# A two-layer cross-attention kernel: inputs by batch, weights in parts on ScalarE's queue, double-buffered split parts, and a new operation order

## What was changed

The tokens of batches 2 to 7 and the rows of x are loaded one batch at a time, each after the one before has landed, and stand between the writes and reads of the stacks on SyncE's queue. The weights behind the first projections, and the long bias vectors, move to ScalarE's queue, the two MLP weights in halves. The tile of q and k parts of layer 0 (`qkp`) becomes two, so that a batch's rounding waits for the write of the batch two before. The residual bias is added batch by batch on GpSimd. The order of operations is new on all engines; a few waits on DVE are added for it.

```diff
-        qkp = sb("qkp", [P, 3, QK], BF16)
+        qkp = [sb(f"qkp{i}", [P, 3, QK], BF16) for i in range(2)]
...
             def loaded(b):
-                pe.wait_ge(S["in_xc1" if b == 1 else "in_xc2" if b == 2 else "in_xc"], 32)
+                if b == 1:
+                    pe.wait_ge(S["in_xc1"], 32)
+                else:
+                    pe.wait_ge(S["in_xc"], 32 * (b - 1))
...
-                    pe.wait_ge(S["in_w2"], 48)
+                    pe.wait_ge(S["in_wcp"], 16)
...
                 if b == 0 and h == 0:
-                    pe.wait_ge(S["in_w2"], 48)
+                    pe.wait_ge(S["in_wfc"], 32)
...
+                if b == 0:
+                    pe.wait_ge(S["in_wpj"], 32)
                 tokens_out(fill(VR, "down", b)[:, 0:D], hT, w_pj).then_inc(S["v_full"], 1)
...
             def opening():
-                qk(0); vv(0); k1(0); vv(1); qk(1); k1(1)
+                qk(0); k1(0); qk(1); vv(0); k1(1); vv(1)
...
-                max0(0, 0); max0(0, 1); max0(0, 2); max0(0, 3); qk(2); max0(0, 4); max0(0, 5); max0(0, 6); max0(0, 7); k1(2)
-                neg0(0); qk(3); max0(1, 0); max0(1, 1); max0(1, 2); max0(1, 3); max0(1, 4); exp0(0, 0); exp0(0, 1); exp0(0, 2)
-                exp0(0, 3); exp0(0, 4); max0(1, 5); exp0(0, 5); max0(1, 6); exp0(0, 6); max0(1, 7); exp0(0, 7); k1(3); neg0(1)
...
+                max0(0, 0); max0(0, 1); max0(0, 2); max0(0, 3); max0(0, 4); max0(0, 5); max0(0, 6); max0(0, 7); qk(2); neg0(0)
+                k1(2); max0(1, 0); max0(1, 1); max0(1, 2); max0(1, 3); max0(1, 4); max0(1, 5); max0(1, 6); max0(1, 7)
+                exp0(0, 0); exp0(0, 1); exp0(0, 2); exp0(0, 3); exp0(0, 4); k1(3); exp0(0, 5); exp0(0, 6); exp0(0, 7); neg0(1)
+                qk(3); sums0(0); vv(2); turn0(0); flip0(0); max0(2, 0); max0(2, 1); max0(2, 2); out0(0); exp0(1, 0); max0(2, 3)
...
-            def load_tokens():
-                sp.dma_start(xTs[:, 2], xT[2]).then_inc(S["in_xc2"], 16)
-                sp.dma_start(cTs[:, 2], cT[2]).then_inc(S["in_xc2"], 16)
-
-            def load_rows():
-                sp.dma_start(res[:, 0], x[0]).then_inc(S["in_r0"], 16)
-                sp.dma_start(vec[:, VB:], vecs[VB:].partition_broadcast(P)).then_inc(S["in_vec"], 16)
-                sp.dma_start(w_o[:], wo).then_inc(S["in_wo"], 16)
-                sp.dma_start(w_q1[:], wq1).then_inc(S["in_wq1"], 16)
-
-            def load_rest():
-                sp.dma_start(xTs[:, 3:NB], xT[3:NB].rearrange("b p c t -> p b c t")).then_inc(S["in_xc"], 16)
-                sp.dma_start(cTs[:, 3:NB], cT[3:NB].rearrange("b p c t -> p b c t")).then_inc(S["in_xc"], 16)
-                sp.dma_start(res[:, 1:NB], x[1:NB].rearrange("b t d -> t b d")).then_inc(S["in_r"], 16)
-
-            def load_last():
-                for dst, src in ((w_cp, wcp), (w_fc, wfc), (w_pj, wpj)):
-                    sp.dma_start(dst[:], src).then_inc(S["in_w2"], 16)
-
-            load_bias(); load_tokens(); dk1_write(0); load_rows(); k1_stack(0); dk1_write(1); load_rest(); k1_stack(1)
-            load_last(); dq0_write(2); dk0_write(2); dk1_write(2); q0_stack(2); m0_rows(1); k0_stack(2); k1_stack(2)
...
+            def tokens(b):
+                if b >= 3:
+                    sp.wait_ge(S["in_xc"], 32 * (b - 2))
+                sp.dma_start(xTs[:, b], xT[b]).then_inc(S["in_xc"], 16)
+                sp.dma_start(cTs[:, b], cT[b]).then_inc(S["in_xc"], 16)
+
+            def rows_in(b):
+                if b >= 1:
+                    sp.wait_ge(S["in_r"], 16 * b)
+                sp.dma_start(res[:, b], x[b]).then_inc(S["in_r"], 16)
+
+            load_bias(); dk1_write(0); k1_stack(0); tokens(2); rows_in(0); dk1_write(1); k1_stack(1); tokens(3); dk0_write(2)
+            dq0_write(2); rows_in(1); dk1_write(2); k0_stack(2); q0_stack(2); m0_rows(1); k1_stack(2); rows_in(2); tokens(4)
+            dk0_write(3); dq0_write(3); dk1_write(3); k0_stack(3); q0_stack(3); k1_stack(3); rows_in(3); m0_rows(2); tokens(5)
+            dk0_write(4); dq0_write(4); dk1_write(4); dq1_write(0); k0_stack(4); q0_stack(4); m0_rows(3); q1_stack(0)
...
-            zero_pads(0); clear_values(0); one_values(0); clear_values(1); one_values(1); zero_pads(1); v_out(0); qk_rest(0)
-            k1_out(0); qk_low(0); v_out(1); abs_max(); k1_out(1); set_flag(); clear_values(2); one_values(2); clear_values(3)
-            one_values(3); top0(0, 0); top0(0, 1); top0(0, 2); top0(0, 3); top0(0, 4); top0(0, 5); top0(0, 6); top0(0, 7)
...
+            zero_pads(0); clear_values(0); one_values(0); clear_values(1); one_values(1); zero_pads(1); qk_rest(0); qk_low(0)
+            k1_out(0); v_out(0); abs_max(); qk_rest(1); k1_out(1); v_out(1); qk_low(1); set_flag(); clear_values(2)
+            one_values(2); clear_values(3); one_values(3); top0(0, 0); top0(0, 1); top0(0, 2); top0(0, 3); top0(0, 4)
+            top0(0, 5); top0(0, 6); top0(0, 7); split0(0); k1_out(2); top0(1, 0); top0(1, 1); top0(1, 2); top0(1, 3); top0(1, 4)
...
+            def load_vectors():
+                act.dma_start(vec[:, VB:], vecs[VB:].partition_broadcast(P)).then_inc(S["in_vec"], 16)
+
+            def load_out0():
+                act.dma_start(w_o[:], wo).then_inc(S["in_wo"], 16)
+
+            def load_query1():
+                act.dma_start(w_q1[:], wq1).then_inc(S["in_wq1"], 16)
+
+            def load_out1():
+                act.dma_start(w_cp[:], wcp).then_inc(S["in_wcp"], 16)
+
+            def load_up(c):
+                act.dma_start(w_fc[:, c], wfc[:, c]).then_inc(S["in_wfc"], 16)
+
+            def load_down(a_):
+                act.dma_start(w_pj[:, a_ * TH:(a_ + 1) * TH], wpj[:, a_ * TH:(a_ + 1) * TH]).then_inc(S["in_wpj"], 16)
 
...
             def qk_high(b):
                 act.wait_ge(S["a_free"], AR.count("qk", b))
-                if b >= 1:
-                    act.wait_ge(S["dq0_w"], 32 * b)
-                    act.wait_ge(S["dk0_w"], 16 * b)
-                a(qkp[:, 0], qk32[:], ACT.Copy).then_inc(S["qk_hi"], 1)
+                if b >= 2:
+                    act.wait_ge(S["dq0_w"], 32 * (b - 1))
+                    act.wait_ge(S["dk0_w"], 16 * (b - 1))
+                a(qkp[b % 2][:, 0], qk32[:], ACT.Copy).then_inc(S["qk_hi"], 1)
...
-            qk_out(0); qk_high(0); qk_middle(0); k1_high(0); dk0_write(0); dq0_write(0); k1_middle(0); qk_out(1); k0_stack(0)
-            q0_stack(0); qk_high(1); k1_high(1); qk_middle(1); k1_middle(1); dq0_write(1); dk0_write(1); qk_out(2); q0_stack(1)
-            k0_stack(1); qk_high(2); k1_high(2); m0_rows(0); qk_middle(2); k1_middle(2); qk_out(3); prob_0(0, 0); prob_0(0, 1)
...
+            qk_out(0); qk_high(0); qk_middle(0); dk0_write(0); dq0_write(0); k1_high(0); qk_out(1); k1_middle(0); qk_high(1)
+            k0_stack(0); q0_stack(0); qk_middle(1); k1_high(1); dk0_write(1); dq0_write(1); k1_middle(1); k0_stack(1)
+            q0_stack(1); qk_out(2); load_out0(); qk_high(2); m0_rows(0); qk_middle(2); load_vectors(); k1_high(2); k1_middle(2)
+            prob_0(0, 0); prob_0(0, 1); prob_0(0, 2); prob_0(0, 3); prob_0(0, 4); prob_0(0, 5); prob_0(0, 6); prob_0(0, 7)
+            load_query1(); qk_out(3); qk_high(3); k1_high(3); sums0_out(0); qk_middle(3); k1_middle(3); at0_turned(0)
+            prob_0(1, 0); prob_0(1, 1); prob_0(1, 2); prob_0(1, 3); prob_0(1, 4); prob_0(1, 5); prob_0(1, 6); prob_0(1, 7)
...
-            def bias_x0():
-                pool.wait_ge(S["in_r0"], 16)
-                pool.wait_ge(S["in_vec"], 16)
-                g.tensor_tensor(res[:, 0], res[:, 0], vslice("bo"), ALU.add).then_inc(S["xb_ok"], 1)
-
-            def bias_x():
-                pool.wait_ge(S["in_r"], 16)
-                g.tensor_tensor(res[:, 1:NB], res[:, 1:NB], vslice("bo").unsqueeze(1).broadcast_to([P, NB - 1, D]),
-                                ALU.add).then_inc(S["xb_ok"], 1)
+            def x_bias(b):
+                if b == 0:
+                    pool.wait_ge(S["in_vec"], 16)
+                pool.wait_ge(S["in_r"], 16 * (b + 1))
+                g.tensor_tensor(res[:, b], res[:, b], vslice("bo"), ALU.add).then_inc(S["xb_ok"], 1)
...
-            scale_biases(); key_bias(); one_rows(0); one_rows(2); k1_rest(0); k1_low(0); qk_rest(1); k1_rest(1); qk_low(1)
-            k1_low(1); bias_x0(); one_rows(1); one_rows(3); one_rows(4); one_rows(5); clamp_mask(); qk_rest(2); k1_rest(2)
-            bias_x(); qk_low(2); k1_low(2); qk_rest(3); k1_rest(3); qk_low(3); k1_low(3); power0(0); qk_rest(4); x1_bias(0)
...
+            scale_biases(); one_rows(0); one_rows(1); one_rows(2); one_rows(3); one_rows(4); one_rows(5); key_bias(); k1_rest(0)
+            k1_low(0); clamp_mask(); k1_rest(1); k1_low(1); qk_rest(2); qk_low(2); k1_rest(2); k1_low(2); x_bias(0); x_bias(1)
+            qk_rest(3); k1_rest(3); qk_low(3); k1_low(3); x_bias(2); power0(0); x1_bias(0); power1(0); qk_rest(4); qk_low(4)
...
```

(99 more changed lines are left out.)

116 lines of the change are left out of this document (17 added, 99 removed).

## The program it belongs to

```python
# layer 0
q = hidden_state @ Wq + bq;  k = encoder_hidden_state @ Wk + bk;  v = encoder_hidden_state @ Wv + bv
scores = jnp.einsum('bkgld,bksd->bkgls', q, k) * scale + encoder_attention_mask[:, :, None, :, :]
out = jnp.einsum('bkgls,bksd->bkgld', jax.nn.softmax(scores, axis=-1), v)
x = out.transpose(0, 3, 1, 2, 4).reshape(b, l, H) @ Wo + bo + hidden_state
x = (x - mu) * jax.lax.rsqrt(var + EPS) * gamma + beta
# layer 1
q = (layer_norm(x, ln1_w, ln1_b) @ q_w + q_b)...; k, v = (ctx @ k_w + k_b)..., (ctx @ v_w + v_b)...
attn = jax.nn.softmax(jnp.where(mask, q k^T * scale, mask_value), axis=-1)
hidden = (attn @ v) @ cproj_w + cproj_b + x
y = jax.nn.gelu(layer_norm(hidden, ln2_w, ln2_b) @ fc_w + fc_b, approximate=True) @ proj_w + proj_b
return hidden + y
```

## The kernel as it stood

| | before |
|---|---|
| time, median of 3 runs | 284.92 us (284.08 to 286.0) |
| profiled execution | 284.1 us, span 282.3 us |
| busy: PE, PEld | 215.7 us (76%), 172.5 us (61%) |
| busy: DVE, ACT, POOL | 148.7, 138.9, 73.4 us |
| DMA | 25.64 MB, mean 91 GB/s |
| tokens of one batch (128 KB), issue to landing | median 2.9 us (x), 3.5 us (context) |
| tokens of batches 3 to 7 (640 KB) | 9.2 us (x), 15.9 us (context) |

### Its profile

One profiled execution on the slowest core, in us unless ns is written; L12 is line 12 of the kernel. 1 busy time (PEld: TensorE's weight loads), 2 busy tenths in 40 slices (PEclk: granted clock), 3 DMA queues, 4 the chain that ended last, 5 costly groups with the idle time before them and its releaser, 6 DMA issues. The chain is left out here.

```text
span 282.3 us, 5198 instructions
## 1 busy us (share of the span) xinstructions
PE 215.7 (76%) x1825; PEld 172.5 (61%) x1825; DVE 148.7 (53%) x385; ACT 138.9 (49%) x325; POOL 73.4 (26%) x104
## 2 busy tenths in 40 slices
PE   8702602956959669688989939999999997969975
PEld 7602502816638347366587537778778887868864
DVE  6831800731755779747889749567534643411200
ACT  2230101514642856628649725548976748273330
POOL 1425800704051641604114103103212220010100
PEclk9985855695997999979999997999999999989999
DMA  6668687844444363841723333112204022000000
GB/s 202 177 144 214 122 188 239 263 113 76 114 74 123 76 138 69 136 120 37 117 69 77 96 76 79 45 41 52 60 0 105 2 51 56 4 19 2 19 20 19
DMA packets 33387, 25.64 MB, mean 91 GB/s; under 512 B 24400, under 2 KB 29904, under 8 KB 32720
## 3 DMA queue, kind: packets, MB, share of 16 engines
q1 hardware_dynamic: 30174, 22.93, 34.2%
q10 hardware_dynamic: 3186, 2.37, 3.4%
HBM read 18.82 MB, written 6.16 MB: 89 GB/s over the span
## 5 line engine op out<-in xcount | busy, mean ns | idle before, releaser
L673 DVE TENSOR_REDUCE negm<-VB 128x4 f32<-128x512 f32 x64 | 41.7, 680 | 33.1 <-PE VB L325 33.1
L325 PE MATMUL VB<-KS,QS 96*128 96x128 bf16 x256 | 23.6, 235 | 21.0 <-DMA QS<-dq 11.3
L930 ACT ACTIVATE prob<-AB 128x512 f32<-128x512 f32 x64 | 33.6, 628 | 6.2 <-PE AB L341 6.1
L451 PE MATMUL AB<-yT,w_fc 128*128 128x128 f32 x256 | 33.1, 285 | 4.5 <-ACT prob L936 3.2
L325 PEld LDWEIGHTS VB<-KS,QS 96*128 96x128 bf16 x256 | 19.3, 106 | 26.8 <-DMA QS<-dq 11.5
L451 PEld LDWEIGHTS AB<-yT,w_fc 128*128 128x128 f32 x256 | 31.4, 200 | 5.3 <-ACT prob L936 3.7
L264 PE MATMUL VB<-w_pj,hT 128*128 128x256 f32 x128 | 29.4, 382 | 1.6 <-ACT hT L968 1.6
L968 ACT ACTIVATE hT<-AB,col 128x128 f32<-128x128 f32 x64 | 18.3, 368 | 19.6 <-PE AB L451 19.5
L264 PEld LDWEIGHTS VB<-w_pj,hT 128*128 128x128 f32 x128 | 23.8, 190 | 5.4 <-ACT hT L968 2.4
L680 DVE TENSOR_REDUCE negm<-VB 128x4 f32<-128x512 f32 x32 | 20.5, 683 | 8.9 <-PE VB L396 8.8
L269 PE MATMUL AB<-xTs,w_qk 128*128 128x128 f32 x64 | 12.4, 357 | 14.1 <-DMA cTs<-in_cT 14.1
(11 more groups left out here) (110 smaller groups left out, 413.4 us busy)
## 6 DMA issues: line engine op xcount, KB each, us to landing
QS<-dq SPq DMA_DIRECT2D x14, 192.0 KB, 3.0
QS<-dq SPq DMA_DIRECT2D x14, 128.0 KB, 2.9
dk<-k1p SPq DMA_DIRECT2D x8, 192.0 KB, 5.3
KS<-dk SPq DMA_DIRECT2D x8, 192.0 KB
dq<-q1p SPq DMA_DIRECT2D x8, 192.0 KB, 2.5
dq<-qkp SPq DMA_DIRECT2D x12, 96.0 KB, 2.6
KS<-dk SPq DMA_DIRECT2D x8, 128.0 KB
w_fc<-in_wfc SPq DMA_DIRECT2D x1, 1024.0 KB, 8.9
```

The lines of the kernel that those rows point to most:

```text
L325: last = mm(bank[:, j * P:(j + 1) * P], QS0[b % 2][0:M0, k * G0 + j], KS0[b % 2][0:M0, k], start=j == 0, stop=not masked, skip_group_check ...
L451: last = mm(bank[:, m * P:(m + 1) * P], w_fc[:, c, r * P:(r + 1) * P], yT[:, c], start=m == 0 and c == 0, stop=c == C - 1, skip_group_chec ...
L673: v.tensor_reduce(negm0[:, k * TH:(k + 1) * TH], VR.bank("max0", b, k)[:].rearrange("p (g k) -> p g k", g=TH), AX.X, ALU.max, negate=True) ...
L930: a(prob0[k][:].rearrange("p h t -> p (h t)"), AR.bank("exp0", b, k)[:], ACT.Exp).then_inc(S["a_free"], 1)
```

## A guess before measuring

The prediction took the kernel as bound by TensorE, idle for 66.6 of 282.3 us. Its terms, 14 (batch 3's wait) + 5 (first stack) + 3.5 (clock), sum to about 22.5 us saved, giving 263 us, range 253 to 275.

## Measured

Run time went up by 1.4%.

The changed kernel takes 288.15 us (median of 4 runs, 287.81 to 290.32) beside 285.21 us before: the ratio is 1.0144, with a 95% interval of 1.0077 to 1.0211. It is slower by about 1.4%, where 263 us and a faster kernel were forecast. The profiled execution has a span of 288.5 us.

The account below looks back on a forecast made before the run.

Parts of the forecast that it names:

- the two longest waits stand in the opening: TensorE's opening: waits of 14.1 us (projection of batch 3) and 11.3 us (first query stack) delay the first exponential matmul to 52.5 us.
- the 14.1 us wait goes away whole: Opening, projection of batch 3: needing 128 KB instead of 640 KB and moved behind the second batch's maxima, it saves 14 us.
- the wait for the first stack becomes 4 to 6 us shorter: Opening, first query stack, 11.3 us: late split of batch 0 and competing vector and weight loads go away; booked as 5 us.
- 3 to 4 us of granted clock come back: TensorE at 40 to 60 us, granted clock 0.66: a shorter gap returns 3 to 4 us, booked as 3.5.
- the second split buffer ends ScalarE's waits for the writes of the batch before: ScalarE: a second split buffer ends its waits for the previous batch's writes; no size given.
- the middle gives back only a few us: Middle, where TensorE stalls on chains: may lose a few us of the early gain, though the new order may close some stalls.
- the last stage can't shrink: Later stage, TensorE busy 20.0 of 20 us: early gains reach the end only as an earlier start of it.
- The strongest way to a slower kernel: SyncE's queue waits for landings before next loads, about 13 times some 3 us, ahead of stack writes: about 292 us; slower 0.05.
- the new loads hold up the stacks: Follow-up rival, SyncE's stacks: loads spread among them delay them; old loads in the new order would give 275 to 284 us.

## Afterwards

### Why the prediction was wrong

The main cause of the measured outcome, 288.15 us instead of the forecast 263, is the place of the layer-1 key reads in SyncE's DMA queue. These reads bring the second layer's split keys back from DRAM. Those of batches 0 to 6 stand ahead of transfers that TensorE needs sooner, and the queue stands still while such a read waits for its own write to land, or for its buffer. With nothing but those seven reads moved later in that list, the changed kernel fell from 288.15 to 270.57 us (1.0144 to 0.9384 of the kernel before).

Not all of that is the change's doing. The old list had most of these reads at much the same places. New is that each of the first four stands ahead of a batch's tokens, which now come one batch at a time (only the first stood ahead of tokens before), and that batch 6's stands ahead of a query read of the second layer. What the move would give in the kernel before was not tried. Against that kernel, the changed one reaches the first sums with v (exponentials times v, the first result of a batch in layer 0) 3.3 us earlier (54.00 us instead of 57.27), takes 12.5 us longer from there to the last sums of the second layer (210.4 us instead of 198.0), and 3.0 us less from there to the end.

- **That the two longest waits stand in the opening, 14.1 us for the context tokens of batch 3 and 11.3 us for the first stack, and that removing them pays at the end: right.** With the key reads of batches 0 to 3 alone moved later, the first sums started 10.7 us earlier than in the changed kernel, and the last sums of the second layer 9.3 us earlier.
- **That the 14.1 us wait goes away whole because batch 3 now needs 128 KB instead of 640 KB: wrong, and the step that failed.** TensorE's own waits for tokens fell from 14.1 to 7.0 us in all, since other work now stands ahead of batch 3, but the first sums came only 3.3 us earlier. When the tokens landed was set by when the queue came to them and by what else was in flight, more than by their size. In the changed kernel the smaller transfer was issued at 37.09 us, later than the large one before (31.72 us, behind 8.6 us of waiting for the clearing of a key stack on GpSimd), since the queue issued nothing for 7.4 us until batch 1's keys had landed. It then took 10.8 us and landed at 47.9 us, as before at 47.6. With the key reads of batches 0 to 6 moved later, the same 128 KB were issued at 24.35 us and landed in 2.4 us. With those reads moved later and the old large transfers kept, the context was issued at 24.71 us, landed in 8.7 us, and the kernel took 268.62 us; with the small ones 270.57 us. Both ratios are 0.938. The sum booked 14 us to the loads by batch. With the reads moved they are worth 6.9 us of the opening (first sums at 42.85 us instead of 49.79), and the stretch from there to the last sums is 9.8 us longer with them. The trace of before could have shown it: how long a transfer stood behind others in its queue was not asked.
- **That the wait for the first stack becomes 4 to 6 us shorter: over-sized.** It went from 11.3 to 8.7 us.
- **That 3 to 4 us of granted clock come back: wrong in sign.** In the 40 to 60 us that the forecast named, the granted clock was 0.64 instead of 0.66; from 60 to 180 us it fell from 0.93 to 0.83, and the same 1,825 matmuls took 224.5 us instead of 215.7. The changed kernel idles at many places in the middle, and the clock stood lower there. With the seven key reads moved later the matmuls took 216.0 us.
- **That the second split buffer ends ScalarE's waits for the writes of the batch before: right.** They were 13.5 us (7.5 us for the keys, 6.0 us for the queries) and are gone after the change.
- **That the middle gives back only a few us: wrong.** PE's idle time between 60 and 180 us rose by 9.0 us (25.8 to 34.8). Part of it is the same cause: with the key reads of batches 4 to 6 alone moved later, the waits for the second layer's maxima rows and query stacks (5.1 and 8.2 us) fell to 0.5 us, the stretch from the first to the last sums fell from 210.4 to 200.1 us, and the kernel took 281.53 us. With all seven reads moved later, one such wait of 5.3 us was back.
- **That the last stage can't shrink: nearly right.** From the last sums to the end it became 3.0 us shorter, and it is 24.0 to 24.4 us in all six kernels with the new order on the compute engines, whatever the loads.
- **The strongest way to a slower kernel was named nearly right.** It said that SyncE's queue would stand in landings ahead of stack writes, and gave 292 us (13 times 3 us would be 39 us; how 292 follows is not said). But it looked at the landings of the new loads, which the waits of SyncE's queue do not show, and not at those of the stack writes, and its chance of 0.05 was far too low.

That the new loads hold up the stacks was tested, and it holds in part. With the old loads and the changed lists as they were, the kernel took 294.96 us (1.0344), more than with the new ones, and the second layer's waits in the middle stayed. But TensorE idled 29.8 us between 60 and 180 us instead of 34.8, and the stretch from the first to the last sums was 4.8 us shorter. So the loads by batch gain in the opening and lose in the middle: before the reads were moved they were worth some 2% in all, and afterwards nothing. The Trainium skill, page "DMA: Bandwidth & Descriptors", section "Issuing engines are not separate DMA queues", says that transfers issued by different engines run on the same 16 DMA engines and interleave; no run here moves the weights to the other queue alone, so none shows it. The same page, in the section on the anatomy of one DMA (written for GpSimd's path), says that waits on semaphores happen on the issuing sequencer and not on the DMA engines. The 7.4 us in which SyncE issued nothing are that case here.

Open: moving the key reads lets the queue go on, and it also takes 384 KB of reads each out of a busy stretch. With all seven moved, the first-layer query parts of batch 1 took 4.0 us to land instead of 6.5 us (median of two transfers), though they are issued on ScalarE's queue. So the bytes may carry a part of the gain; the runs do not separate the two. What the second tile of split parts, and the new lists of TensorE, DVE and ScalarE, are worth one by one was not measured. The old lists with the new loads took 296.15 us (1.0366), but there GpSimd waited up to 11.6 us for rows that its old list met too early, so that run does not separate order from loads. The waits of the first layer's maxima for their stacks stay in the fastest kernels; whether two stack buffers or TensorE's list set them was not tried.

### What to carry to other kernels

A wait for a transfer can be read as three parts: the time until the queue comes to it, the time that other bytes in flight cost it, and its own bytes. Here 128 KB of tokens were issued at 37.09 us and landed in 10.8 us, and with other reads moved out of the way they were issued at 24.35 us and landed in 2.4 us, so ask for the first two before shrinking the last. In a queue that is worked off in order, a read that follows its own write stops everything behind it until the write has landed, here 4.8 and 8.9 us from its issue, so put transfers that are needed next between the two. When a new order changes several engines' lists, look for the first item in each queue that waits for a landing, and ask what stands behind it. When two kernels take the same time, compare them by stage: the small and the large loads differ by 6.9 us in the opening and by 9.8 us the other way in the middle.

### What was not expected of the hardware

Writes of one size to DRAM took very different times to land. The layer-1 keys of 192 KB took 4.77 us from issue to landing at 15.78 us, and 8.93 us at 24.90 us, with a key read of 384 KB, tokens and rows issued on the same queue in the 4.3 us ahead. The mean busy share of the DMA engines does not tell them apart: 0.61 in the first stretch, 0.57 in the second. The last of the three 8 KB maxima rows of batch 2 took 9.85 us from 75.10 us on, behind about 1 MB of stack reads and rows issued on its queue in the 8 us before, and beside 512 KB of weights issued at 74.42 us on the other. The size of a transfer alone told little of its landing.
